# Masking the scores of the first two query tiles on TensorE and taking their maxima by a plain reduction

## The diff under test

For units 0, 1 and 2 TensorE adds the causal mask in PSUM by a second matmul (identity by a bf16 copy of the mask, repeated for each head, on the diagonal 128 columns of each). It has 512 columns in unit 0 and 256 in each of units 1 and 2. VectorE then takes the negated maxima of all heads of the unit with one plain reduction of 128x512, in place of four, two and two custom operations. Units 3 to 10 are as before. ScalarE makes the copy of the mask once at the start.

```diff
+        causal_q = sb("causal_q", [P, P], BF16)
...
-            pe.wait_ge(s["const_b"], 2)
+            pe.wait_ge(s["const_b"], 3)
...
                     o = ps[:, PS_MX + w % RING, 0:gn * cols].rearrange("p (g c) -> p g c", g=gn)
-                    pe.matmul(o, qs[:, n_mx % 4, bass.ts(i, P)], kpad[:, kb, g0:g0 + gn, 0:cols], start=True, stop=True,
-                              skip_group_check=True).then_inc(s["mx_ps"], 1)
+                    t = pe.matmul(o, qs[:, n_mx % 4, bass.ts(i, P)], kpad[:, kb, g0:g0 + gn, 0:cols], start=True,
+                                  stop=gn == 1, skip_group_check=True)
+                    if gn > 1:
+                        t = pe.matmul(o[:, :, i * P:cols], ident_b[:, :],
+                                      causal_q[:, :].rearrange("p (g c) -> p g c", g=1).to_broadcast([P, gn, P]),
+                                      start=False, stop=True, skip_group_check=True)
+                    t.then_inc(s["mx_ps"], 1)
...
+            copy(causal_q[:, :], cst[:, C_CAUSAL:C_CAUSAL + P]).then_inc(s["const_b"], 1)
...
-                        for h in range(gn):
+                        if gn > 1:
+                            r = dve.tensor_reduce(
+                                nm[:, :].rearrange("p (g i) -> p g i", i=TT)[:, g0:g0 + gn, i:i + 1],
+                                ps[:, PS_MX + w % RING, 0:gn * cols].rearrange("p (g c) -> p g c", g=gn), AX_X, ALU.max, negate=True)
+                        for h in range(gn if gn == 1 else 0):
                             part = slice(h * cols, (h + 1) * cols)
                             r = dve.tensor_tensor_reduce(
```

## The program it belongs to

```python
xn = _layernorm(x)
latent = xn @ Wc_down
q = (latent @ Wq_up).reshape(16, 512, 16, 8)          # 16 heads of 8
k, v = split(latent @ Wkv_up)                         # one k and v for all heads
att = einsum('bthd,bsd->bhts', q, k) / sqrt(8)
att = softmax(where(causal, att, -inf), axis=-1)
attn = einsum('bhts,bsd->bthd', att, v).reshape(16, 512, 128) @ Wc_proj
...                                                   # ffn: top 2 of 8 experts, 128 -> 512 -> 128, gelu, layer norm
return x + attn + ffn
```

## Baseline

| | |
|---|---|
| time, median of 3 runs | 1198.75 us (1196.36 to 1202.86) |
| profiled execution, its span | 1204.65 us, 1202.9 us |
| TensorE matmuls busy | 1087.5 us (90%) |
| VectorE busy | 711.0 us (59%) |
| ScalarE, GpSimd busy | 647.9 us (54%), 517.9 us (43%) |
| chain that ended last | PE 67%, DMA 10%, DVE 9%, POOL 4% |
| experts, from about 340 to 700 us | attention before and after it |

### One profiled run, no edit

The page is one execution under the profiler, slowest core; times in us unless marked ns, Lnnn a source line. Parts: engine busy times, 40 slices in busy tenths (PEclk is TensorE's granted clock), DMA queues, the critical chain, the costliest instruction groups (busy, mean ns, idle before and its releaser), DMA issues.

```text
span 1202.9 us, 22006 instructions
## 1 busy us (share of the span) xinstructions
PE 1087.5 (90%) x7147; PEld 704.4 (59%) x7147; DVE 711.0 (59%) x2962; ACT 647.9 (54%) x1274; POOL 517.9 (43%) x520
## 2 busy tenths in 40 slices
PE   4928999999979999999999999999998998999987
PEld 4914656666646666666666655555554655655554
DVE  7788777777731111111111577778786777778781
ACT  3403776666643333333233576676765666676655
POOL 8818676576411011011010153555545554556460
PEclk9987999999989999999999999899998999999999
DMA  8591121121133343344343411111111111111010
GB/s 241 214 371 49 58 75 51 53 75 53 42 102 124 137 150 128 133 150 137 124 149 121 139 30 38 52 29 55 36 43 52 34 48 35 47 52 36 20 29 19
DMA packets 68673, 106.22 MB, mean 88 GB/s; under 512 B 10881, under 2 KB 37953, under 8 KB 68561
## 3 DMA queue, kind: packets, MB, share of 16 engines
q1 hardware_dynamic: 54752, 64.95, 16.6%
q0 software_dynamic: 13808, 39.88, 10.0%
HBM read 59.14 MB, written 41.42 MB: 84 GB/s over the span
## 4 chain that ended last, share of the span: by engine, by line
PE 67%; DMA 10%; DVE 9%; POOL 4%; issue 4%; SPq 3%; ACT 3%; POOLq 0%; ACTq 0%; DVEq 0%
PE ps L507 14%; PE ps L469 12%; PE ps L548 11%; PE ps L523 11%; DMA xg<-xs 9%; PE ps L537 4%; POOL gy L1057 2%; PE ps L449 2%; DVE yo L879 2%; PE ps L575 2%; PE ps L390 2%; DVE mix L958 1%; PE ps L392 1%; PE ps L391 1%; ACT mix L732 1%
## 5 line engine op out<-in xcount | busy, mean ns | idle before, releaser
L906 DVE CUSTOM_DVE_ANT_0 masked<-later,ps 128x128 bf16<-128x128 f32 (+3 forms) x1024 | 445.9, 483 | 131.1 <-PE ps L507 125.4
L682 ACT ACTIVATE pp<-ps 128x512 f32<-128x512 f32 (+1 forms) x704 | 371.4, 559 | 227.1 <-PE ps L537 223.6
L507 PE MATMUL ps<-kpad,qs 128*128 128x512 f32 (+1 forms) x704 | 315.8, 452 | 52.9 <-DVE nm L906 27.9
L523 PE MATMUL ps<-qs,kpad 128*128 128x512 f32 (+3 forms) x1024 | 278.4, 324 | 0.1
L507 PEld LDWEIGHTS ps<-kpad,qs 128*128 128x128 f32 x704 | 136.9, 195 | 196.9 <-issue 87.6
L668 ACT ACTIVATE hb<-ps,wt 128x512 f32<-128x512 f32 x156 | 107.1, 687 | 200.7 <-PE ps L459 196.0
L523 PEld LDWEIGHTS ps<-qs,kpad 128*128 128x128 f32 x1024 | 185.7, 192 | 15.6 <-ACT pp L682 2.4
L548 PE MATMUL ps<-pp,vv 128*32 128x512 f32 (+3 forms) x2048 | 193.6, 451 | 1.0 <-ACT pp L682 1.0
L537 PE MATMUL ps<-causal_t,ident_b 128*128 128x128 bf16 (+2 forms) x704 | 158.3, 255 | 0.0
L1041 POOL DMA_INDIRECT wt<-in_wpk_dram,widx x39 | 36.4, 934 | 278.5 <-DVE yo L879 277.7
L1034 POOL DMA_INDIRECT xs<-xr,slots x128 | 123.5, 965 | 57.4 <-issue 32.0
(11 more groups left out here) (124 smaller groups left out, 1058.8 us busy)
## 6 DMA issues: line engine op xcount, KB each, us to landing
xs<-zt SPq DMA_DIRECT2D x13, 768.0 KB, 10.9
xg<-xs SPq DMA_DIRECT2D x39, 256.0 KB, 2.8
xs<-yo SPq DMA_DIRECT2D x39, 256.0 KB, 2.0
xr<-in_L_attn_x_dram SPq DMA_DIRECT2D x32, 256.0 KB, 5.3
xhl<-xt SPq DMA_DIRECT2D x16, 512.0 KB, 2.9
xa<-xhl SPq DMA_DIRECT2D x16, 512.0 KB, 3.7
qs<-ms SPq DMA_DIRECT2D x512, 2.0 KB
out_dram<-xr SPq DMA_DIRECT2D x16, 256.0 KB, 2.3
```

Source lines behind the costliest of these rows:

```text
L507: pe.matmul(o, qs[:, n_mx % 4, bass.ts(i, P)], kpad[:, kb, g0:g0 + gn, 0:cols], start=True, stop=True, skip_group_check=True).then_inc(s[" ...
L523: pe.matmul(o[:, h, :], kpad[:, kb, g0 + h, bass.ts(i, P)], qs[:, n_ex % 4, i * P:T], start=(h == 0), stop=False, skip_group_check=True)
L682: act.activation(pp_tile(i)[:, g0:g0 + gn, :], ps[:, PS_EX + w % RING, 0:gn * cols].rearrange("p (g c) -> p g c", g=gn), ACT.Exp, scale=SC ...
L906: r = dve.tensor_tensor_reduce(out=masked[:, w % RING, part], in0=later[:, T - cols:T], in1=ps[:, PS_MX + w % RING, part], scale=-1.0, sca ...
```

## A guess before measuring

The prediction took TensorE to set the pace where the change acts, with VectorE's savings mostly off the path. It summed 29 - 9 - 3 = +17 us to 1216 us, range 1205 to 1228 us.

## Timing with the edit

The edit cost 0.69% of the run time.

The changed kernel takes 1208.37 us (median of 7 runs, 1206.63 to 1212.17) against 1198.75 us before on the same chip: a ratio of 1.0069, with a 95% interval of 1.005 to 1.0087. The medians lie 9.6 us apart (1.0080 by themselves, inside that interval); the ratio of 1.0069 makes it 8.3 us. Its profiled execution took 1208.21 us with a span of 1206.4 us; that of before had been a long one (1204.65 us), so the two traces lie only 3.5 us apart.

The account below looks back on a forecast made before the run.

Parts of the forecast that it names:

- 29 us of added matmuls: On TensorE's chain: masks of 512 and twice 256 columns lengthen each step by some 0.46 us, 29 us in 64 steps.
- 9 us hidden in waits: In about 15 of 41 steps after the experts TensorE waits for gathers anyway; added matmuls cost nothing, some 9 us off.
- 3 us for banks that come free sooner: Where a late VectorE holds a bank, sooner release gives back 3 us of L507's 27.9 us idle time.
- The other side that was named: L507's 27.9 us idle behind L906 mostly goes, masks hide in TensorE's waits: about 1188 us; faster by over 0.5%: 0.09.

## Afterwards

### Why the prediction was right in direction and too high

The forecast was a slowdown of 17 us, to 1216 us, from three terms: 29 us of added matmuls, less 9 us hidden in waits, less 3 us for banks that come free sooner. The kernel went from 1198.75 to 1208.37 us: 9.6 us by the medians, 8.3 us by the ratio of 1.0069, so about half. The time lies inside the stated range of 1205 to 1228 us. The direction was right and the three terms came near what the traces show (28.9, 10.8 and 3.7 us, +14.4 in place of +17); a fourth term was missing.

**The main cause of the slowdown.** The masks make each step that TensorE paces longer by some 0.47 us (11.35 us before, 11.83 after, in the step next to the experts). The forecast had 0.46. 21 steps ahead of the experts and 18 behind them are of this kind: they grew by 9.5 us (from 230.85 to 240.34) and by 8.6 us (from 202.75 to 211.33). With the change in the steps after the experts alone, so that the early steps keep the old form, the kernel was no slower than before (ratio 0.9989, 0.9975 to 1.0004).

**What was hidden.** The forecast took 9 us off for steps that wait for the gathers. 23 of the 41 steps behind the experts are stalled in this way. In 17 of them the masks alone, with VectorE as before, cost 0.04 us in all (215.63 against 215.59 us): they are swallowed whole. At 0.47 us for each of the 23, that is 10.8 us not paid. The forecast had counted only about 15 such steps, which at its own 0.46 us are 6.9 us and not 9; the larger number came nearer, but not by its working.

**What VectorE gave back.** The forecast credited 3 us, for banks that a late VectorE releases sooner. In some 15 of the stalled steps VectorE is late, and the reduction of the first unit stands in the chain: 0.86 us as four custom operations, 0.64 us as one reduction. Over the 23 stalled steps this made 3.7 us (292.78 us with the masks alone, 289.06 with the whole change). Where TensorE sets the pace it made nothing: the reduction alone left 18 such steps at 202.68 us against 202.75.

**The step that failed: the sum took TensorE's clock as given.** In its stalled steps the added matmuls "cost nothing"; the runs showed that there they gave time back. In the first profile of before, the other six stalled steps ran partly at the lower of the two clock levels and took 87.73 us; in the changed kernel they ran at the full clock and took 75.47 us. With the masks alone, VectorE's work unchanged, they took 77.15 us, so 10.6 us in that execution went with the work added to TensorE. In front of the six falls TensorE stood idle twice in a short time, for instance 0.72 and 1.76 us with 3 us between them, ahead of a stretch of 4 us with a mean clock of 0.57. Single waits of 1.3 to 1.5 us did not bring the clock down in the same trace, and one of 5.7 us did (5.2 us in the changed kernel). Two is not a condition: in other profiles a step fell behind a single wait of 1.65 or 1.68 us. The change shortens the waits, here to 0.25 and 1.14 us. That work in the waits does this by itself is shown by the kernel before with three useless matmuls in those six steps: it ran 3.0 us faster (ratio 0.9978, 0.9966 to 0.9991), and five of the six kept their clock. The shorter reduction seems to act in the same way: alone, without masks, it left three of the six at the lower clock in its one profile.

The falls can be counted over all profiles, as stalled steps with a mean clock under 0.9, without the two around the wait of 5.7 us. The two profiles of the kernel before have six and five of them, the one with the reduction alone three, the one with the useless matmuls two. With masks there were none in either profile of the changed kernel, none with the masks alone, and one with the change behind the experts only.

The Trainium skill's page "TensorE: Matmul & The Clock Gate" (section "HAM oscillation — how this bites in real kernels") describes a kernel whose matmuls wait for DMA again and again and which pays a stretch at half rate after each such wait. The trace of before agrees in kind, with the mean clock of 0.57 in the 4 us that follow the two waits; but its waits are shorter, and they are for GpSimd and VectorE.

**The budget.** For the two traces: +9.5 and +8.6 for the masks, -3.7 for the reduction, -10.6 for the clock, and -0.3 for the start, the experts and the end, together +3.5 us, which is the difference of the spans (1206.4 - 1202.9). The medians differ by 9.6 us because the profiled execution of before was 5.9 us above its median. As an estimate from these numbers, the clock gives back some 4 to 5 us in a usual run; on another chip the change cost 7.4 us, which would leave 6 to 7. Both figures put the whole rest down to the clock, though the unchanged stretch with the experts also varied by up to 7.4 us between profiles. The medians with the masks alone say the same: 10.8 us over the kernel before, where the steps that TensorE paces grew by 17.5 us.

The granted clocks of single runs agree in size. On that other chip they average 0.981 over 24 runs of the kernel before and 0.984 over five of the changed one. If TensorE set the pace throughout, 0.003 of 1204 us is, as an estimate, some 4 us; a part of it can lie in a stretch where the clock costs no time (last section). How many steps at the lower clock a usual run of before has stays open: only two of its executions were profiled, with six and five, and their clocks of 0.971 and 0.974 are as low as the lowest of the 24 runs (0.974 to 0.987).

**The other side that was named** (all the idle time behind the custom operations goes and the masks hide, 1188 us) failed for the 39 steps without waits, in which there is nothing to hide in. The reduction alone, without its masks, reached 7.1 us less than before (ratio 0.9942); the masks cost more than that.

### What to carry to other kernels

Price an added instruction by the kind of step it falls into: in a step that the engine paces it costs its full time, in one that waits for something else it cost nothing here, so a change of this sort belongs, if anywhere, only in the stalled steps (which no run here tried by themselves). Where TensorE waits often, look at the granted clock behind them before summing: work that fills a wait can be worth more than its zero price, and a shorter reduction on another engine can act on the clock as well. And compare an execution's time with the median before reading a difference of two traces as the result.

### What was not expected

Useless matmuls made the kernel before faster, by 0.22%. The mean granted clock of an execution is a poor measure of this: between 80 and 107 us it was 0.56 before and 0.94 after, yet the first group's maxima were turned at 100.42 and 100.63 us. Of the 0.021 between the mean clocks (0.971 and 0.992), some 0.0085 (27 us x 0.38 / 1203 us) thus cost no time at all.
